# Message passing of a graph network: seven gather slots, groups of 14 steps, broadcast rows stored sixteen times, two turned one-hots; edge statistics moved to the first blocks of the counting stage

### What does this kernel compute?

```python
edge_feat = _mlp(edge_attr, W_edge, b_edge, g_edge, beta_edge)     # 4 -> 96, relu, batch norm over all edges
row, col = (edge_index[0], edge_index[1])
message = jnp.concatenate([x[row], x[col], edge_feat], axis=1)
message = _mlp(message, W_msg, b_msg, g_msg, beta_msg)             # 288 -> 96, relu, batch norm over all edges
agg = jax.ops.segment_sum(message, col, num_segments=n)
return agg + node_feat
```

### Which lines change?

- The message stage is unrolled over 14 steps instead of 4, and the gathered rows have seven slots instead of four. A slot is free when its squares are taken (`squared`) and its sums are made on TensorE (`summed`); before, when the squares were added.
- The turned one-hot and the parts of the visited block have two buffers each, so a visit waits for the matmuls of the visit before the last.
- The row of destinations of each step is stored sixteen times, and each copy is read by eight partitions.
- The first and last visits come from a smaller table, mostly from the step before, and the table is made by one matmul; destinations are kept as 16-bit numbers.
- In the counting stage the first five blocks take 8, 6, 6, 5 and 5 units of edge statistics and each of the other twenty takes one; before, each took two. The closing zero matmul of a window is now the opening one of the next.
- The second load of `x` is issued after all loads of the counts.

The diff, cut to its core (the arithmetic of the group loops, the tables of visits in the setup and renamings are left out):

```diff
-GROUP = 4
+GROUP = 14
+SLOTS = 7
+assert GROUP % SLOTS == 0 and GROUP % 2 == 0
...
 
...
-        k.dst_row = nc.dram_tensor("dst_row", (STEPS, STEP), F16, kind="Internal").ap()
+        k.dst_row = nc.dram_tensor("dst_row", (STEPS, COPIES, STEP), F16, kind="Internal").ap()
...
             sp.wait_ge(step_row, 1)
-            sp.dma_start(k.dst_row.rearrange("(p a) e -> p (a e)", a=2), step_h[0:HALF, :]).then_inc(k.row_stored, 16)
+            for copy in range(COPIES):
+                sp.dma_start(k.dst_row[:, copy, :].rearrange("(p a) e -> p a e", a=2),
+                             step_h[0:HALF, :].rearrange("p (a e) -> p a e", a=2)).then_inc(k.row_stored, 16)
...
+        def units_of(d):
+
+            early = len(EARLY)
+            if isinstance(d, int) and d < early:
+                first = sum(EARLY[0:d])
+                return [(first + n, n) for n in range(EARLY[d])]
+            return [(d + (sum(EARLY) - early), 2)]
+
+        def for_blocks(eng, one_block):
+
+            early = len(EARLY)
+            for d in range(early):
+                one_block(d, d % 2)
+            with eng.Fori(0, (NB - early) // 2) as two:
+                for odd in (1, 0):
+                    one_block(two * 2 + (early + 1 - odd), odd)
...
+            def one_block(d, odd):
+                for n, _ in units_of(d):
+
+                    if not isinstance(n, int) or n:
+                        sp.wait_ge(u_done, n)
+                    load(n)
...
-            def window(d, j, done):
-                w = d * WINDOWS + j
-                last = last_of(pe, w)
+            def open_bank(w, j):
 
                 pe.wait_ge(window_out, w + 1)
-                pe.matmul(ps[:, j % 2, 0:2], k.ident_h[:, :], zeros[:, :], start=True, stop=False, skip_group_check=True)
+                return pe.matmul(ps[:, j % 2, 0:2], k.ident_h[:, :], zeros[:, :], start=True, stop=False,
+                                 skip_group_check=True)
+
+            def window(d, j, done, last):
                 with pe.Fori(done + 1, last + 1) as i:
                     pe.wait_ge(hot_ready, i + 5)
                     for t in range(BATCH):
@@ -542,9 +555,7 @@
                                        hot_w[:, bass.ds(i & 1, 1), t, :].rearrange("p a s -> p (a s)"),
                                        start=False, stop=False, skip_group_check=True)
                     mm.then_inc(hot_used, 1)
-                pe.matmul(ps[:, j % 2, 0:2], k.ident_h[:, :], zeros[:, :], start=False, stop=False,
-                          skip_group_check=True).then_inc(window_done, 1)
-                return last
+                open_bank(d * WINDOWS + (j + 1), j + 1).then_inc(window_done, 1)
...
-            def one_block(d, odd, first=False):
-                done = last_of(pe, d * WINDOWS - 1)
+            def one_block(d, odd):
+                units = units_of(d)
+                done, last = last_of(pe, d * WINDOWS - 1), last_of(pe, d * WINDOWS)
                 for j in range(WINDOWS):
-                    done = window(d, j, done)
-                    if j % 2 == 0 and not first:
+                    after = last_of(pe, d * WINDOWS + (j + 1)) if j < WINDOWS - 1 else None
+                    window(d, j, done, last)
+                    done, last = last, after
+                    if j % 2 == 0 and not (isinstance(d, int) and d == 0):
                         turn(d - 1, 1 - odd, j // 2)
-                    if j % 4 == 0:
-                        edges(d, j // 4)
-
-            one_block(0, 0, first=True)
-            with pe.Fori(0, NB // 2) as two:
-                for odd in (1, 0):
-                    one_block(two * 2 + (2 - odd), odd)
+                    for n, at in units:
+                        if at == j:
+                            edges(n)
+
+            open_bank(0, 0)
+            for_blocks(pe, one_block)
...
+            def rectified(n):
+                act.wait_ge(u_done, n + 1)
+                if not isinstance(n, int) or n:
+                    act.wait_ge(u_summed, n)
+                nc.scalar.activation(u[:, :, :], ps_u[:, :, 0:U_EDGES], ACT.Relu,
+                                     accum_out=u_sums[:, 0, bass.ds(n, 1)]).then_inc(u_taken, 1)
+
+            def squares(n):
+                act.wait_ge(u_taken, n + 1)
+                nc.scalar.activation(u[:, :, :], u[:, :, :], ACT.Square,
+                                     accum_out=u_sums[:, 1, bass.ds(n, 1)]).then_inc(u_summed, 1)
+
+            def one_block(d, odd):
+                units = units_of(d)
                 for j in range(WINDOWS):
                     window(d, odd, j)
-                    if j % 2 == 0 and not first:
+                    if j % 2 == 0 and not (isinstance(d, int) and d == 0):
                         turn(d - 1, j // 2)
-                    if j % 2 == 1:
-                        edges(d, j // 4, j // 2 % 2)
-
-            one_block(0, 0, first=True)
-            with act.Fori(0, NB // 2) as two:
-                for odd in (1, 0):
-                    one_block(two * 2 + (2 - odd), odd)
+                    for n, at in units:
+                        if len(units) > 1 and j == at:
+                            rectified(n)
+                            squares(n)
+                        elif len(units) == 1 and j == at + 1:
+                            rectified(n)
+                        elif len(units) == 1 and j == at + 3:
+                            squares(n)
+
+            for_blocks(act, one_block)
...
-                if m == RING:
-                    sp.wait_ge(x_free, 1)
-                    load_x(sp, x_again)
+            sp.wait_ge(x_free, 1)
+            load_x(sp, x_again)
...
-FIRST_VISIT, LAST_VISIT, VISIT_SHIFT = range(3)
+FIRST_VISIT, LAST_VISIT, VISIT_BLOCKS = range(3)
+MANY = 32
+assert NB < MANY
 
 
 def step_entry(eng, k, g, q, column):
 
-    return eng.value_load(k.visit_tabs[0:1, bass.ds(g * 2 + (q // 2 + (2 * column + q % 2) * HALF), 1)])
+    row = 2 * column + q % 2
+    return eng.value_load(k.visit_tabs[row:row + 1, bass.ds(g * (GROUP // 2) + q // 2, 1)])
+
+
+def step_visits(eng, k, g, q, before):
+
+    blocks = step_entry(eng, k, g, q, VISIT_BLOCKS)
+    return before + 1, before + (blocks >> 5), before - (blocks & (MANY - 1)) + 1
...
-        hot_t = sb("e_hot_t", [P, STEP], BF16)
-        q_now = sb("e_q_now", [P, 3, D], BF16)
+        hot_t = sb("e_hot_t", [P, 2, STEP], BF16)
+        q_now = sb("e_q_now", [P, 2, 3, D], BF16)
...
-        z = sb("e_z", [P, RING_G, STEP_TILES, D], F32)
+        z = sb("e_z", [P, SLOTS, STEP_TILES, D], F32)
...
                 if not starts(g, q, 2):
                     first = step_entry(sp, k, *step_before(g, q), FIRST_VISIT)
-                    sp.wait_ge(hot_t_ready, first)
+                    sp.wait_ge(q_copied, first)
                 sp.dma_start(dst_rows[:, a, :],
-                             k.dst_row[bass.ds(g * GROUP + q, 1), :].rearrange("a e -> (a e)").partition_broadcast(P)) \
+                             k.dst_row[bass.ds(g * GROUP + q, 1), :, :].rearrange("a c e -> (a c) e").unsqueeze(1)
+                             .broadcast_to([COPIES, P // COPIES, STEP])) \
                     .then_inc(dst_in[a], 16)
...
             for s in range(STEPS):
-                if s >= RING_G:
-
-                    pool.wait_ge(sq_added, s - RING_G + 2)
+                if s >= SLOTS:
+
+                    pool.wait_ge(squared, s - SLOTS + 1)
+                    pool.wait_ge(summed, s - SLOTS + 1)
                 for j in range(STEP_TILES):
                     t = s * STEP_TILES + j
-                    nc.gpsimd.indirect_dma_start(z[:, s % RING_G, j, :], None, k.p_rows,
+                    nc.gpsimd.indirect_dma_start(z[:, s % SLOTS, j, :], None, k.p_rows,
                                                  bass.IndirectOffsetOnAxis(k.rows[:, t:t + 1], 0)) \
-                        .then_inc(rows_in[s % RING_G], 16)
+                        .then_inc(rows_in[s % SLOTS], 16)
...
             def turned_hot(g, q, entry):
                 first, last, shift = entry
                 with dve.Fori(first, last + 1) as x:
-                    dve.wait_ge(dst_in[q % 2], g * 32 + (q // 2) * 16 + 16)
+                    dve.wait_ge(dst_in[q % 2], g * (GROUP // 2 * 16) + (q // 2) * 16 + 16)
 
                     dve.wait_ge(q_done, x + 1)
-                    nc.vector.tensor_scalar(hot_t[:, :], dst_rows[:, q % 2, :], k.block_node[:, bass.ds(x - shift, 1)],
-                                            None, ALU.is_equal).then_inc(hot_t_ready, 1)
-                    nc.vector.tensor_copy(q_now[:, :, :], k.q[:, bass.ds(x - shift, 1), :, :]
+                    nc.vector.tensor_scalar(hot_t[:, bass.ds(x & 1, 1), :].rearrange("p a e -> p (a e)"), dst_rows[:, q % 2, :], k.block_node[:, bass.ds(x - shift, 1)],
+                                            None, ALU.is_equal)
```

(97 more changed lines are left out.)

75 lines of the change are left out of this document (27 added, 48 removed).

### What does the profiler show before the change?

The page is one execution under the profiler, slowest core; times in us unless marked ns, Lnnn a source line. Parts: engine busy times, 40 slices in busy tenths (PEclk is TensorE's granted clock), DMA queues, the critical chain, the costliest instruction groups (busy, mean ns, idle before and its releaser), DMA issues. The chain is left out here.

```text
span 3310.5 us, 70499 instructions
## 1 busy us (share of the span) xinstructions
PE 2567.5 (78%) x19059; PEld 1967.6 (59%) x19060; DVE 1440.1 (44%) x3266; ACT 815.6 (25%) x1637; POOL 888.1 (27%) x1115
## 2 busy tenths in 40 slices
PE   2777888799999928667777777877888787787469
PEld 1334444699999915345565556656666665566357
DVE  6887665544444444533333333323333333333642
ACT  1356887411111111112121221211111111111110
POOL 2222111000000000024554544444444444443000
PEclk9999887799999969866666666566565556556789
DMA  3011111100000150012121211111111111111000
GB/s 131 27 42 42 67 67 65 39 2 2 2 2 2 61 204 1 4 31 49 47 50 44 49 47 45 45 45 44 45 45 44 43 44 44 41 44 34 3 1 15
DMA packets 89390, 137.39 MB, mean 42 GB/s; under 512 B 28386, under 2 KB 67570, under 8 KB 89278
## 3 DMA queue, kind: packets, MB, share of 16 engines
q1 hardware_dynamic: 64190, 97.15, 9.2%
q0 software_dynamic: 25088, 38.59, 5.1%
HBM read 105.31 MB, written 30.34 MB: 41 GB/s over the span
## 5 line engine op out<-in xcount | busy, mean ns | idle before, releaser
L1253 POOL DMA_INDIRECT e_z<-p_rows,rows x784 | 753.6, 961 | 826.3 <-DVE e_sq_sum L1296 561.4
L830 PE MATMUL ps_hop<-y,counts 128*128 128x192 f16 x6250 | 526.0, 248 | 18.4 <-DVEq L754 9.5
L830 PEld LDWEIGHTS ps_hop<-y,counts 128*128 128x128 f16 x6250 | 522.2, 99 | 22.1 <-DVE y L782 10.8
L1412 PEld LDWEIGHTS ps_e_seg<-e_z,e_hot 128*128 128x128 f32 x1760 | 369.8, 301 | 225.3 <-issue 216.8
L1412 PE MATMUL ps_e_seg<-e_z,e_hot 128*128 128x96 f32 x1760 | 383.8, 391 | 103.2 <-DVE e_hot L1289 75.4
L1268 DVE TENSOR_SCALAR e_hot_t<-e_dst_rows,block_node 128x512 bf16<-128x512 f16 x220 | 78.3, 356 | 875.2 <-remote 613.0
L1398 PE MATMUL ps_e_z<-e_q_now,e_hot_t 128*128 128x96 bf16 x2640 | 244.2, 274 | 239.0 <-DVE e_q_now L1270 232.1
L1347 ACT ACTIVATE e_z<-e_z 128x384 f32<-128x384 f32 x196 | 102.4, 522 | 1274.9 <-DVE e_z L1277 1138.4
L1398 PEld LDWEIGHTS ps_e_z<-e_q_now,e_hot_t 128*128 128x128 bf16 x2640 | 218.4, 138 | 307.0 <-DVE e_hot_t L1268 273.8
L515 DVE TENSOR_TENSOR hot_w<-iota_w,places_now 128x1600 f16<-128x1600 f16 x300 | 296.9, 990 | 161.0 <-PE ps_counts L540 131.4
L540 PE MATMUL ps_counts<-hot_w,hot_p 128*128 x1196 | 283.2, 366 | 74.9 <-DVE hot_p L515 38.5
(11 more groups left out here) (308 smaller groups left out, 2675.4 us busy)
## 6 DMA issues: line engine op xcount, KB each, us to landing
e_dst_rows<-dst_row SPq DMA_DIRECT2D x196, 128.0 KB
count_rows<-attr_split SPq DMA_DIRECT2D x25, 800.0 KB, 3.4
counts<-count_rows SPq DMA_DIRECT2D x25, 800.0 KB, 9.7
e_z<-p_rows,rows POOLq DMA_INDIRECT x784
attr_parts<-attr_split SPq DMA_DIRECT2D x9, 784.0 KB, 8.9
e_attr<-attr_parts SPq DMA_DIRECT2D x196, 36.0 KB
attr<-attr_parts SPq DMA_DIRECT2D x50, 140.6 KB
counts<-in_attr_rows SPq DMA_DIRECT2D x1, 1568.0 KB
```

The lines of the kernel that those rows point to most:

```text
L830: mm = pe.matmul(ps[:, r, 0:2 * D], k.counts[:, m, b, :], y[:, odd, b, :], start=b == 0, stop=b == NB - 1)
L1253: nc.gpsimd.indirect_dma_start(z[:, s % RING_G, j, :], None, k.p_rows, bass.IndirectOffsetOnAxis(k.rows[:, t:t + 1], 0)) \
L1412: mm = pe.matmul(to, hot[:, j, :], z[:, q, j, :], start=False, stop=False, skip_group_check=True)
```

### How fast was the old version?

| | us |
|---|---|
| median of 3 runs | 3325.31 (3322.98 to 3325.6) |
| the profiled execution | 3312.22 |
| its span | 3310.5 |
| TensorE matmul busy | 2567.5 (78%) |
| VectorE busy | 1440.1 (44%) |
| GpSimd busy | 888.1 (27%) |
| ScalarE busy | 815.6 (25%) |

### What was expected?

Prediction: with the lockstep broken, GpSimd's gather issue or TensorE bounds a message step at 5.6 us; 3325 - 370 (messages) - 30 (counting) + 10 (stores and setup) is about 2935 us, range 2790 to 3200 us.

### Faster or slower?

The edit saved 4.0% of the run time.

The changed kernel takes 3194.42 us, the median of 4 runs (3190.87 to 3198.68), beside 3325.45 us of the kernel before in the same runs: a ratio of 0.9604, with a 95% interval of 0.9587 to 0.9622. It is 131 us faster, a third of the 390 us that were forecast, and 3194.42 us lies inside the stated range only at its very end.

What follows compares the result with a forecast made beforehand.

Steps and rivals of the forecast that it cites:

- the stated range: Whole kernel: predicted time between 2790 and 3200 us, around 2935 us.
- The sign: Whole kernel: faster by over 0.2% given 0.91, within 0.2% 0.03, slower 0.06.
- what then bounds a step: Message stage: GpSimd's issue, four gathers in 5.0 us, or TensorE's 5.9 us at the low clock; 5.6 us a step taken.
- the 370 us forecast for the stage: Message stage: 196 steps, each 1.9 us shorter, 5.6 us instead of 7.5 us.
- the sum: Whole kernel: 3325 - 370 (messages) - 30 (counting) + 10 (sixteen stores and setup), about 2935 us.
- The rival with the landing of the broadcast rows: Message stage: the loads' landing depends on gathers in flight, step 7.5 or 7.9 us, 3400 us in all; slower given 0.06.
- the circle: Message stage: gathers, their slots and loads of broadcast rows run in lockstep, in bursts of two steps per 15 us.
- The strongest way to a slower kernel: Message stage: more gathers in flight lengthen the burst, step stays 7.5 or reaches 7.9 us, 3400 us; slower given 0.06.
- the ring: Message stage: the gather slots, seven for four; deeper, they might only keep more gathers in flight.
- the wrong sign: Counting stage: moving edge statistics to the first blocks, where ScalarE is less busy, was to save some 30 us.

### Why was the prediction wrong?

**The main cause.** The kernel became 131 us faster because the message stage of 196 steps fell from 1596.5 to 1458.3 us. Beside gathers the other engines get on slowly, and the change leaves VectorE and TensorE less often waiting for each other there; with that TensorE's granted clock rose from 0.61 to 0.70. Put back one at a time in the changed kernel: with each visit waiting for the matmuls of the visit just before, as with a single turned one-hot, the stage takes 81 us more; with three loads from the table of visits for each step on VectorE instead of one, 48 us more (in a kernel whose counting stage, long done by then, differs too); with four slots and groups of four steps, 16 us more; with one copy of the destinations instead of sixteen, 0 us. All but the last rest on one run each. They add up to 145 us beside the 138 us gained, but parts that were put back one at a time need not add up, and the new rule for freeing a slot and the computed addresses of TensorE's matmuls were not put back.

**What the long wait was for.** Before it makes a turned one-hot, VectorE waits for the row of destinations and for TensorE's signal (a semaphore) that the matmuls of an earlier visit are done. In the kernel before, that is the visit just before. Ahead of the one-hot at 2217.53 us the matmuls of that visit and VectorE's passing of the wait for the row (line 1267) are

```profile
2210.34 1.17 PE L1398 MATMUL ps_e_z<-e_q_now,e_hot_t 128*128 128x96 bf16 x12
```

```profile
L1267 DVEq ALU_OP  x1: 2/2/2, 2211.2 to 2211.2; - x1
```

The row was there, and the matmuls are recorded as done at 2211.51 us, but by the trace's semaphore records their signal rose at 2217.06 us, 2.5 us after the last gather of the burst had begun, and the one-hot followed. From 1800 to 2600 us the kernel before has 60 gaps over 2.5 us ahead of a turned one-hot, 378 us in all; 46 of them, 337 us, end with that signal, and in each of the 46 VectorE had passed the wait for the row before. Over the whole stage 79 of the 220 signals rise more than 1 us after the recorded end of their matmuls, 446 us in sum; without gathers none does. With the second buffer VectorE waits for the visit before the last, whose signal has mostly risen. Its wait put down to no engine fell from 313.8 to 35.1 us in 800 us, and its wait put down to nothing rose from 95.9 to 182.7 us.

**Where the time lies: TensorE's busy time at its clock.** From the first to the last sum of squares, the kernel before, the changed one, the one without gathers and the one with gathers that nobody reads (in this order; first TensorE's busy time and, third from the end, its granted clock):

```profile
1498.00:3063.00 1565.00, 1230.33 (x6687) 939.41 (x6686) 510.25 (x1260) 295.36 (x581) 738.37 (x768) 0.61 0.18 45
```

```profile
1535.00:2945.00 1410.00, 1106.49 (x6688) 830.87 (x6686) 518.79 (x1260) 303.32 (x581) 740.60 (x756) 0.70 0.19 50
```

```profile
1508.00:2543.00 1035.00, 887.32 (x6681) 660.10 (x6679) 510.47 (x1260) 300.13 (x580) 0.00 (x0) 0.86 0.10 32
```

```profile
1532.00:2945.00 1413.00, 1109.42 (x6687) 830.62 (x6686) 519.57 (x1261) 303.49 (x581) 743.52 (x756) 0.70 0.21 50
```

The change makes this stretch 155 us shorter. 124 us of them are shorter busy time of TensorE for the same matmuls, at a granted clock of 0.70 instead of 0.61, and 31 us are less idle time. In the same way 222 of the 378 us that gathers nobody reads cost are busy time. With each visit waiting for the one just before, 40 of the 81 us more are busy time, at a granted clock of 0.67, and 41 us idle time. No run holds the clock still, so how much the waits alone cost, and whether they are what lowers the clock, is not shown.

**What was right.** The forecast said that the stage runs in bursts, that VectorE and GpSimd stand idle between them, and that seven slots and a second turned one-hot loosen this. GpSimd's wait for slots fell from 271.8 to 212.9 us in 800 us. The sign was right too, and the setup of 10 us for the copies measured 13.8 us.

**The step that failed: what then bounds a step.** The prediction set a step of the message stage at 5.6 us, between GpSimd's issue of four gathers (5.0 us) and TensorE's busy time (5.9 us), as if the two ran side by side and did not touch each other. The step came out at 7.23 us. TensorE's busy time is 1106.49 us over 195 steps, 5.7 us a step, near the 5.6; what the forecast left out is TensorE's idle time of 1.6 us a step, which was 1.7 us before and nearly stayed. Without any gathers the same kernel has a step of 5.31 us, and with all gathers issued into a buffer that nobody reads it has 7.25 us. So 5.6 us is nearly the step of a kernel without gathers, and what the gathers cost is no wait for rows. Of the 370 us forecast for the stage, 138 came. Two readings behind the sum were off as well: two steps in 15 us, 7.5 us each, is one stretch of the trace, while the mean step before was 8.03 us, and from 1800 to 2200 us there are 51 steps and not 53, 6.1 us of TensorE each.

**What in those engines is held up.** The start of the stage shows it best, where the changed kernel issues 28 gathers without a pause from 1489.1 to about 1524 us. TensorE has one visit of twelve matmuls there, whose addresses come from a register. The first five come within 1.2 us, from 12 us after the first gather; then they come one at a time:

```profile
1506.38 0.24 PE L1420 MATMUL ps_e_z<-e_q_now,e_hot_t 128*128 x1 [3.27 <-issue]
1508.51 0.24 PE L1420 MATMUL ps_e_z<-e_q_now,e_hot_t 128*128 x1 [1.89 <-issue]
```

Their starts lie 2.1, 2.8 or 3.5 us apart, that is three, four or five times 0.70 us. And 0.70 us is what one small operation of TensorE's sequencer, the part that reads the instructions and does the register work, mostly takes there (PEldq in the rows). From 1502.5 to 1523 us, then over the whole stage in the changed kernel, and over the whole stage without gathers (ns min/median/max):

```profile
L1420 PEldq SEQ_ASSERT  x15: 5/700/736, 1502.8 to 1521.1; - x15
```

```profile
L1420 PEldq FUSED_REGOPS  x1321: 2/46/727, 1500.7 to 2939.8; - x189
```

```profile
L1417 PEldq FUSED_REGOPS  x1321: 46/46/90, 1497.5 to 2538.0; - x189
```

In the message stage of the changed kernel 418 register, branch and semaphore operations of TensorE, VectorE and SyncE are recorded at over 0.6 us; without gathers not one. With the 48 us that two more loads a step cost on VectorE, this shows that such small operations are held up. The kernel before has fixed addresses for those twelve matmuls, and its trace has them within 0.67 us, ten microseconds into its first burst (first line; the second is VectorE's next one-hot):

```profile
1479.30 0.67 PE L1398 MATMUL ps_e_z<-e_q_now,e_hot_t 128*128 128x96 bf16 x12
...
1491.93 0.35 DVE L1268 TENSOR_SCALAR e_hot_t<-e_dst_rows,block_node 128x512 bf16<-128x512 f16 x1 [19.00 <-remote]
```

That does not make fixed addresses free of it: the changed kernel was not yet slow ten microseconds into its burst either, and the signal of these twelve matmuls rose only at 1491.46 us. VectorE's six loads ahead of that one-hot are recorded at 0.30 to 0.31 us each and end at 1474.8 us, so the 19.0 us are mostly the wait for this signal. In the changed kernel's first burst the slow operations of TensorE run from 1503.5 us, 14 us after the first gather began, to 1528.8 us, some 5 us after the last was issued. Why the first microseconds pass freely (VectorE works on until 2234.91 us in the burst that began at 2229.64), whether issue or transfer of the gathers is to blame, and how it happens inside the chip stay open.

The shared port of VectorE and GpSimd would be another explanation. The Trainium skill, page "SBUF — State Buffer", section "SBUF: two separate sides", says that on the engines' side of SBUF only this pair contends and that TensorE never waits on anyone there. By that rule the port can't be the whole cause here, as TensorE is held up too, with matmuls 2.1 and 3.5 us apart in the burst.

**The rival with the landing of the broadcast rows.** The forecast took the loads of the broadcast rows for a part of the circle and counted the sixteen copies among the things that break it. That was wrong. With one copy the stage takes 1458.1 us instead of 1458.3, and in the kernel before the wait that looked like one for that load was one for TensorE's signal, as told above. The strongest way to a slower kernel, a burst that grows with the ring, is there in the first step, which comes 46.9 us after the stage's start instead of 30.6 us, but in the steady state the steps got shorter.

**The counting stage had the wrong sign.** The prediction gave it 30 us less, as ScalarE was busy 162.90 of 200 us in its last third and units were taken away there. TensorE was busier, with 171.00 of the same 200 us, and was left out. The stage took 29.7 us more, 572.3 instead of 542.6 us. By the starts of ScalarE's evictions the third, fourth and fifth blocks, now with 6, 5 and 5 units, take 34.6, 33.9 and 33.9 us instead of 25.8, 25.3 and 25.6 us, and the late blocks with one unit instead of two take 17.0 us on average, as before. With two units in every block and the rest of the stage as changed, the late blocks take some 19 us and the stage 588.9 us. So moving the units does bring some 20 us; what was missed is the other part of the diff in that stage. It makes the closing matmul of a window also the opening one of the next, which waits for the eviction of the window before, and pulls loads from the table forward. It costs some 46 us. Which of the two does it was not tried.

**A term that was missing.** The load of `x` behind the loads of the counts was in the diff and not in the sum. It gives the first layer's 24.9 us: VectorE's gap ahead of the second layer's normalisation fell from 25.9 to 0.9 us.

The sum as it came, of the spans: +14 setup, +30 counting, -25 first layer, -138 messages, +2 the rest, -117 us.

### What carries over to other kernels?

Do not take the slower of two engines' own busy times as the floor of a pipeline in which GpSimd issues gathers: run it once without the gathers and once with gathers that nobody reads, and the difference between waiting for data and being held up is plain (5.31 and 7.25 us a step here). Where such bursts can't be avoided, keep register loads out of the engines that run beside them (two a step cost 48 us here), and give each consumer a second buffer so that it need not wait for a signal that is raised in the middle of a burst (81 us here). A wait that the profile puts down to no engine is not yet a wait for the DMA whose semaphore stands there: here it was TensorE's signal, up to 11.5 us after the recorded end of its matmuls. One copy of the rows instead of sixteen changed the stage by 0.2 us and would have saved the setup 13.8 us.

### What was not expected of the hardware?

- 784 gathers of 128 rows of 384 bytes, landing in a buffer that nobody reads, make a stage of 1060.1 us into one of 1461.4 us, though the engines beside them wait for none of them.
- Beside gathers, single register operations of TensorE's sequencer take up to 0.73 us; without gathers the same operations take at most 0.09 us. In an unbroken burst of 28 gathers TensorE's matmuls come 2.1 to 3.5 us apart.
- In the kernel before, 79 of 220 signals of TensorE rise more than 1 us, and up to 11.5 us, after the recorded end of their matmuls; without gathers all 220 rise within 0.02 us.
- Two more loads of one number each for a step, with their arithmetic, cost 48 us over 196 steps, 0.25 us a step in the mean.
- TensorE's granted clock follows the gathers as well: from 1800 to 2200 us it is 0.85 without them, 0.70 with gathers that nobody reads and 0.69 in the changed kernel.
